# Output weights in places of their own, and the query weights split on GpSimd and VectorE in a decoder layer

### What is the reference?

```python
x = layernorm(x + self_attention(x))        # 32 heads of 16, rotary, causal, qkv 512 -> 1536, out 512 -> 512
x = layernorm(x + cross_attention(x, ctx))  # below
x = layernorm(x + base(x) + 2 * low_rank_experts(x))  # top 2 of 8, rank 16

def cross_attention(hidden, ctx):           # 4 x 256 rows of 512; ctx 4 x 64 rows of 512
    q = rmsnorm((hidden @ q_proj_w.T).reshape(B, Q, 32, 128).transpose(0, 2, 1, 3), q_norm_w)
    k = rmsnorm((ctx @ k_proj_w.T).reshape(B, KV, 8, 128).transpose(0, 2, 1, 3), k_norm_w)
    v = (ctx @ v_proj_w.T).reshape(B, KV, 8, 128).transpose(0, 2, 1, 3)
    k, v = repeat(k, 4), repeat(v, 4)
    attn = softmax(q @ k.T / sqrt(128) + mask)
    return (attn @ v).transpose(0, 2, 1, 3).reshape(B, Q, 4096) @ o_proj_w.T
```

### What was edited?

The output weights of cross attention get eight places of their own (`wo`), where later the folded products `vw` stand; the attention output `attT` moves onto the 2 KB of the bias tile `outbs`, and with that `att_columns(0)` waits for the residual sum (`o_res`). The query weights load into places that fall free early. GpSimd takes the key root first, then splits chunks 0 to 3, makes the residual sum, and splits chunk 4; VectorE splits chunks 5 to 7 in query rounds 2 to 4. The turn and the copy of the normed keys move from the end of the self attention into its round 2.

```diff
-SLOTS, HI_SLOTS = 7, 3
+SLOTS, WIDE = 10, 184
 
 OUT_LAG, XT_SLOTS = 5, 4
-QKV0, CV0, CK0, WO0, OUT0, WQ0, BASE0 = 0, 3, 5, 7, 15, 16, 24
+CV_SLOTS, CK_SLOTS, OUT_SLOT = (3, 4), (5, 6), 5
+WQ_SLOTS = ((0, 7), (1, 8), (2, 9), (3, 4), (10, 6), (0, 7), (1, 8), (2, 9))
+BASE_SLOTS = (5, 4)
+BY_POOL = 5
...
-        raw = [at(f"raw{s}", 8 * s, [P, KC, 512], F32) for s in range(SLOTS)]
-        low = [at(f"low{s}", 8 * s, [P, KC, 512], F32R) for s in range(SLOTS)]
-        high = [at(f"high{s}", 56 + 8 * s, [P, KC, 512], F32R) for s in range(HI_SLOTS)]
+        places = [8 * s for s in range(SLOTS)] + [WIDE]
+        raw = [at(f"raw{s}", kb, [P, KC, 512], F32) for s, kb in enumerate(places)]
+        part = [at(f"part{s}", kb, [P, KC, 512], F32R) for s, kb in enumerate(places)]
+        low, high = part[0:3], part[7:10]
+        wo = [at(f"wo{g}", 80 + 8 * g, [P, KC, 512], F32) for g in range(XG)]
...
-        attT = at("attT", 142, [P, KC, P], F32)
+        attT = at("attT", 162, [P, KC, P], F32)
...
-        WQ_BY_ACT = 2
-        BASE_HI, GATE_BANK = (XG - 1 - 2) % HI_SLOTS, 5
+        KEYS_ROUND, KEYS_BANK = 2, 1
+        GATE_BANK = 5
         X1_BANKS, X2_BANKS, BASE_BANKS, LOW_BANK = (3, 2), (0, 3), (2, 3), 4
 
-        def wq_high_done(g):
-            if g == WQ_BY_ACT:
-                return wq_hi_act, 1
-            return wq_hi, g + 1 - (g > WQ_BY_ACT)
+        def wq_low_done(g):
+            return (wq_lo, g + 1) if g < BY_POOL else (wq_lo_dve, g + 1 - BY_POOL)
...
+                load(CV_SLOTS[n], wvT[n], d_cv[n])
             for n in range(2):
-                load(CK0 + n, wkT[n])
-
-            freed = [(qkv_mm, 2), (qkv_mm, 3), (qkv_mm, 5), (cv_mm, 1), (cv_mm, 1), (ck_mm, 1), (ck_mm, 1)]
-            freed += [(vw_mm, 2 * g + 2) for g in range(XG)] + [(o_mm, 1)] + [(q_mm, g + 1) for g in range(XG)]
-            for g in range(XG):
-                sp.wait_ge(*freed[WO0 + g - SLOTS])
-                load(WO0 + g, woT[g])
-                if g == 2:
-                    sp.wait_ge(stk_mm, FILLS)
-                    sp.dma_start(xres[:], x).then_inc(d_late, 16)
-                    sp.dma_start(outbs[:], outb.partition_broadcast(P)).then_inc(d_late, 16)
-            sp.wait_ge(*freed[OUT0 - SLOTS])
-            load(OUT0, wout.rearrange("(k p) n -> p k n", p=P))
-            for g in range(XG):
-                sp.wait_ge(*freed[WQ0 + g - SLOTS])
-                load(WQ0 + g, wqT[g])
+                load(CK_SLOTS[n], wkT[n], d_ck[n])
+
+            load_wo(0)
+            sp.wait_ge(qkv_mm, 2)
+            load_wq(0)
+            load_wo(1)
+            sp.wait_ge(qkv_mm, 3)
+            load_wq(1)
+            sp.wait_ge(rope_done, 3)
+            load_wo(2)
+            sp.wait_ge(qkv_mm, 5)
+            load_wq(2)
+            sp.wait_ge(stk_mm, FILLS)
+            sp.dma_start(xres[:], x).then_inc(d_late, 16)
+            sp.dma_start(outbs[:], outb.partition_broadcast(P)).then_inc(d_late, 16)
+            sp.wait_ge(b_done, 5)
+            load_wo(3)
+            sp.wait_ge(cv_mm, 1)
+            load_wq(3)
+            for g in range(4, 7):
+                load_wo(g)
+            sp.wait_ge(ck_mm, 1)
+            load(OUT_SLOT, wout.rearrange("(k p) n -> p k n", p=P), d_wout)
+            sp.wait_ge(ck_tr, 1)
+            load_wo(7)
+            sp.wait_ge(s_mm, UNITS)
+            load_wq(4)
             sp.wait_ge(o_mm, 1)
+            load(BASE_SLOTS[0], baseT, d_base)
+            for g in range(BY_POOL, XG):
+                sp.wait_ge(q_mm, g + 1 - BY_POOL)
+                load_wq(g)
...
+            def split_queries(g):
+                raw_slot, high_slot = WQ_SLOTS[g]
+                pool.wait_ge(d_wq[g], 16)
+                pool.wait_ge(*((qkv_mm, 2), (qkv_mm, 3), (qkv_mm, 5), (cv_mm, 1), (ck_mm, 1))[g])
+                nc.gpsimd.tensor_copy(part[high_slot][:], raw[raw_slot][:]).then_inc(wq_hi, 1)
+                pool.wait_ge(wq_hi, g + 1)
+                minus(part[raw_slot][:], raw[raw_slot][:], part[high_slot][:]).then_inc(wq_lo, 1)
+
             pool.wait_ge(ck_ms, 1)
             root(cols(KR, 4), cols(KMS, 4), 4).then_inc(ck_r, 1)
-            pool.wait_ge(d_late, 16 * N_LATE)
-            nc.gpsimd.tensor_tensor(xres[:], xres[:], outbs[:], ALU.add).then_inc(o_res, 1)
+            for g in range(BY_POOL):
+                split_queries(g)
+                if g == BY_POOL - 2:
+                    pool.wait_ge(d_late, 16 * N_LATE)
+                    nc.gpsimd.tensor_tensor(xres[:], xres[:], outbs[:], ALU.add).then_inc(o_res, 1)
...
             def att_columns(w):
+                if w == 0:
+                    act.wait_ge(o_res, 1)
                 act.wait_ge(att_tr, w + 1)
                 copy(attT[:, w], ps[:, COLUMNS_BANK[w], 0:P]).then_inc(attT_sb, 1)
...
+                if u == KEYS_ROUND:
+                    keys_out()
                 if u in TO_COLUMNS:
                     att_columns(TO_COLUMNS[u])
...
-            chunk_here(act, WQ0 + WQ_BY_ACT)
-            act.wait_ge(qkv_mm, 5)
-            copy(high[WQ_BY_ACT % HI_SLOTS][:], raw[(WQ0 + WQ_BY_ACT) % SLOTS][:]).then_inc(wq_hi_act, 1)
             att_columns(W8 - 1)
             vw_high(VW_AFTER[1])
-            keys_out()
             vw_high(VW_AFTER[2])
...
-            def wq_high(g):
-                chunk_here(dve, WQ0 + g)
-                if g < HI_SLOTS:
-                    dve.wait_ge(qkv_mm, 5)
-                else:
-                    dve.wait_ge(q_mm, g - HI_SLOTS + 1)
-                nc.vector.tensor_copy(high[g % HI_SLOTS][:], raw[(WQ0 + g) % SLOTS][:]).then_inc(wq_hi, 1)
-
-            def wq_low(g):
-                s = (WQ0 + g) % SLOTS
-                dve.wait_ge(*wq_high_done(g))
-                tt(low[s][:], raw[s][:], high[g % HI_SLOTS][:].bitcast(F32), ALU.subtract).then_inc(wq_lo, 1)
+            def split_queries(g):
+                raw_slot, high_slot = WQ_SLOTS[g]
+                dve.wait_ge(d_wq[g], 16)
+                nc.vector.tensor_copy(part[high_slot][:], raw[raw_slot][:]).then_inc(wq_hi_dve, 1)
+                dve.wait_ge(wq_hi_dve, g + 1 - BY_POOL)
+                tt(part[raw_slot][:], raw[raw_slot][:], part[high_slot][:].bitcast(F32), ALU.subtract).then_inc(wq_lo_dve, 1)
...
-                if u == UNITS - 2:
-                    wq_high(0)
-                if u == UNITS - 1:
-                    wq_low(0)
             att_rows(W8 - 1)
             vw_low(VW_AFTER[0])
-            wq_high(1)
             vw_low(VW_AFTER[1])
...
-                if HI_SLOTS <= i + 2 < XG:
-                    wq_high(i + 2)
-                    wq_low(i + 2)
+                if BY_POOL <= i + 3 < XG:
+                    split_queries(i + 3)
...
-                chunk_here(pe, WO0 + g)
+                pe.wait_ge(d_wo[g], 16)
...
+                if u == KEYS_ROUND:
+                    pe.wait_ge(ck_nat, 1)
+                    context_turn(KEYS_BANK, knat).then_inc(ck_tr, 1)
```

More of the change, by code:

```diff
@@ L78, in decoder_layer @@
         rot = at("rot", 162, [P, 3, E], F32)
-        zeros = at("zeros", 92, [P, 512], BF16)
+        zeros = at("zeros", 164, [P, 512], BF16)
         stk = [at(f"stk{t}", 112 + 8 * t, [P, H, STK], F32R) for t in range(3)]
@@ L113, in decoder_layer @@
         cen2 = at("cen2", 164, [P, E], F32)
-        sum1 = at("sum1", 190, [P, E], F32)
+        sum1 = at("sum1", 192, [P, E], F32)
         sum2 = at("sum2", 192, [P, E], F32)
@@ L147, in decoder_layer @@
             sem, ("d_x", "d_x2", "d_bq", "d_rope", "d_ident", "d_bv", "d_late", "d_ffn", "d_out"))
-        d_slot = [sem(f"d_slot{s}") for s in range(SLOTS)]
-        d_part = [[sem(f"d_part{n}_{k}") for k in range(KC)] for n in range(CV0)]
+        d_cv, d_ck = ([sem(f"d_{name}{n}") for n in range(2)] for name in ("cv", "ck"))
+        d_wo, d_wq = ([sem(f"d_{name}{g}") for g in range(XG)] for name in ("wo", "wq"))
+        d_wout, d_base = sem("d_wout"), sem("d_base")
+        d_part = [[sem(f"d_part{n}_{k}") for k in range(KC)] for n in range(3)]
         x_hi, x_lo, w_hi, w_lo, w_lo_last, dve_consts, pool_consts = map(
@@ L164, in decoder_layer @@
         x1_tr, x1_hi, x1_lo, x1_done = map(sem, ("x1_tr", "x1_hi", "x1_lo", "x1_done"))
-        wq_hi, wq_hi_act, wq_lo, q_mm, qn_sb, q_sq, q_ms, q_r = map(
-            sem, ("wq_hi", "wq_hi_act", "wq_lo", "q_mm", "qn_sb", "q_sq", "q_ms", "q_r"))
+        wq_hi, wq_hi_dve, wq_lo, wq_lo_dve, q_mm, qn_sb, q_sq, q_ms, q_r = map(
+            sem, ("wq_hi", "wq_hi_dve", "wq_lo", "wq_lo_dve", "q_mm", "qn_sb", "q_sq", "q_ms", "q_r"))
         qt_mm, qt_sb, sc_mm, sc_sb, xp_max, xp_exp, xp_rec, xp_norm = map(
@@ L180, in heads @@
             return ap.rearrange("p (a b) -> p a b", a=n)
-        def chunk_here(eng, n):
-            eng.wait_ge(d_slot[n % SLOTS], 16 * (n // SLOTS + (n % SLOTS >= CV0)))
         def part_here(eng, n, k):
@@ L266, in _, with load, load_wo, load_wq @@
         def _(sp):
-            def load(n, src):
```

(86 more changed lines are left out.)

### Where does the old version spend its time?

One profiled execution on the slowest core, in us unless ns is written; L12 is line 12 of the kernel. 1 busy time (PEld: TensorE's weight loads), 2 busy tenths in 40 slices (PEclk: granted clock), 3 DMA queues, 4 the chain that ended last, 5 costly groups with the idle time before them and its releaser, 6 DMA issues.

```text
span 155.4 us, 2496 instructions; the slowest of 8 cores (153.2 to 155.4 us)
## 1 busy us (share of the span) xinstructions
PE 134.3 (86%) x837; PEld 90.4 (58%) x837; DVE 112.2 (72%) x217; ACT 85.3 (55%) x294; POOL 35.8 (23%) x34
## 2 busy tenths in 40 slices
PE   6299856999999999999999889779969999698850
PEld 2068444885344445344533578569768989596740
DVE  0186999667043787767699999999999349937852
ACT  3364363565458878888465355755855777331100
POOL 8004439430002300000000009422422222000801
PEclk9959977999999999999999999987999999999999
DMA  3989968999997999998957699784000000000002
GB/s 82 234 238 314 230 168 339 354 331 333 335 265 271 339 331 330 318 344 328 299 211 228 192 255 293 202 223 168 4 2 0 4 0 0 2 0 0 4 0 68
DMA packets 8940, 29.68 MB, mean 191 GB/s; under 512 B 1888, under 2 KB 3040, under 8 KB 6240
## 3 DMA queue, kind: packets, MB, share of 16 engines
q1 hardware_dynamic: 8784, 29.40, 60.4%
q10 hardware_dynamic: 144, 0.13, 0.3%
HBM read 29.26 MB, written 0.26 MB: 190 GB/s over the span
## 4 chain that ended last, share of the span: by engine, by line
PE 40%; DVE 22%; DMA 14%; SPq 8%; issue 8%; POOL 3%; ACT 3%; POOLq 1%; DVEq 0%
PE ps L912 10%; DMA maskx<-in_mask 8%; PE ps L1044 8%; DVE low L712 6%; DMA raw<-in_wqT 6%; SPq L278 5%; PE ps L957 5%; PE ps L1175 5%; PE ps L1121 4%; DVE high L707 3%; DVE xprob L797 3%; PE ps L1002 2%; PE ps L931 2%; PE ps L1030 2%; SPq L295 2%
## 5 line engine op out<-in xcount | busy, mean ns | idle before, releaser
L335 POOL TENSOR_TENSOR small<-small 128x4 f32<-128x4 f32 (+1 forms) x12 | 16.9, 1411 | 96.7 <-DVE small L789 65.0
L1121 PE MATMUL ps<-high,x1T 128*128 128x512 f32 x64 | 24.2, 421 | 1.0 <-DVE low L712 0.7
L931 PE MATMUL ps<-high,xs 128*128 128x512 f32 x40 | 15.8, 464 | 4.7 <-ACT high L406 3.4
L712 DVE TENSOR_TENSOR low<-raw,high 128x2048 fp32r<-128x2048 f32 x8 | 18.3, 2289 | 0.2
L1044 PE MATMUL ps<-raw,vTx 128*64 128x512 f32 x64 | 17.0, 616 | 0.0
L459 ACT ACTIVATE prob<-ps,small 128x256 f32<-128x256 f32 x32 | 14.7, 481 | 1.4 <-DVE small L668 1.4
L1121 PEld LDWEIGHTS ps<-high,x1T 128*128 128x128 f32 x64 | 12.3, 193 | 3.9 <-issue 1.6
L406 ACT ACTIVATE high<-raw 128x512 fp32r<-128x512 f32 (+1 forms) x13 | 9.5, 730 | 9.1 <-DMA raw<-in_wqkv 8.3
L675 DVE COPY probT<-ps 128x512 f32<-128x512 f32 x8 | 5.5, 691 | 11.8 <-PE ps L912 11.8
L931 PEld LDWEIGHTS ps<-high,xs 128*128 128x128 f32 x40 | 8.9, 221 | 8.2 <-ACT high L406 4.7
L1175 PE MATMUL ps<-vw,xprobT 128*128 128x256 f32 x96 | 13.2, 288 | 0.0
(11 more groups left out here) (142 smaller groups left out, 261.5 us busy)
## 6 DMA issues: line engine op xcount, KB each, us to landing
raw<-in_woT SPq DMA_DIRECT2D x8, 1024.0 KB, 16.7
raw<-in_wqT SPq DMA_DIRECT2D x8, 1024.0 KB, 10.4
raw<-in_wqkv SPq DMA_DIRECT2D x12, 256.0 KB, 8.1
raw<-in_wvT SPq DMA_DIRECT2D x2, 1024.0 KB, 15.0
raw<-in_wkT SPq DMA_DIRECT2D x2, 1024.0 KB, 19.7
raw<-in_wout SPq DMA_DIRECT2D x1, 1024.0 KB, 14.9
raw<-in_baseT SPq DMA_DIRECT2D x1, 1024.0 KB, 12.8
qkvbs<-in_qkvb SPq DMA_DIRECT2D x3, 256.0 KB, 9.0
```

The lines of the kernel that those rows point to most:

```text
L335: return nc.gpsimd.tensor_tensor(dst, src, cols(MHALF, n), ALU.pow)
L712: tt(low[s][:], raw[s][:], high[g % HI_SLOTS][:].bitcast(F32), ALU.subtract).then_inc(wq_lo, 1)
L931: last = mm(ps[:, t, :], xs[a][:, k, own], (high, low)[b][n][:, k], start=k == i == 0, stop=k == KC - 1 and i == 2)
L1121: last = mm(ps[:, g % 2, :], x1T[a][:, k], w[:, k], start=first and n == 0, stop=final and n == len(ks) * len(passes) - 1)
```

### How long did it take before?

| | before |
|---|---|
| median of 2 timed runs | 156.92 us (156.36 to 157.47) |
| the profiled execution | 157.21 us, span of its slowest core 155.4 us |
| busy PE, DVE, ACT, POOL | 86%, 72%, 55%, 23% of the span |
| VectorE high part of a 128x2048 chunk (L707), low part (L712) | 1.22 us, 2.29 us |
| GpSimd residual sum xres + outbs (L379) | starts at 51.30 us, 1.27 us |
| ScalarE high part of chunk 2 (L406) | starts at 80.05 us, 1.91 us, 0.71 us of waiting for the load ahead of it |
| first sum of layer norm 1 on VectorE (L717) | starts at 83.34 us |

### What was predicted before the run?

ScalarE's in-order wait for GpSimd's late residual sum was taken to bound the kernel: 156.9 us before + 24 delay - 7 given back + 1 for the clock = 175 us, range 168 to 186 us.

### Did it help?

The edit cost 10.9% of the run time.

The kernel after the change takes 174.03 us (median of 11 runs, 173.05 to 175.24), the kernel before 157.16 us (median of 10). The ratio is 1.109, with a 95% interval of 1.105 to 1.113: slower by 11%. The forecast was 175 us, from 168 to 186.

A forecast was written before the change was run, and what follows sets the result against it.

The forecast's parts named there:

- the sum becomes a gate: Self attention round 3: ScalarE's first att_columns, reached at 57.85 us before, must wait for GpSimd's residual sum behind four splits.
- The release at about 82 us, a delay of 24 us: On GpSimd: key root ends at 49.45 us, then four splits (30 to 32 us) and the sum (1.3 us).
- the cost of a split: On GpSimd, per query chunk: subtraction 5.1 us plus copy 2 to 3 us, 7.5 to 8 us in all.
- About 1.5 us given back ahead of the query rounds: Between last attention rounds and layer norm: VectorE, free of the splits of chunks 0 to 2, gives back about 1.5 us.
- About 1 us for a clock that falls: TensorE: its clock falls in the long idle time, adding 1 us.
- Five to six us given back in the query rounds: Query rounds: VectorE, free of five splits, gives back 5 to 6 us; TensorE had waited 2.0 and 1.3 us.
- The way to no slowdown that the forecast weighed: GpSimd splits at VectorE's speed, release about 70 us, 12 us delay, 12 given back: 157 us; chance within 2% 0.03.

### Why was the prediction right?

The main cause of the 16.9 us is a wait of 18.06 us on ScalarE, the same on all eight cores within 0.02 us. The attention tile now lies on the bias tile, so ScalarE's first copy into it in round 3 of the self attention waits for the residual sum, and GpSimd makes that sum only behind four splits of query weights: it ended at 77.2 us instead of 52.6 us. ScalarE is in order, so the exponentials of round 4 and all engines behind them stood still. With the sum ahead of the splits, the loads in the order of need, and the split of chunk 4 held back until layer norm 1 was centred, the kernel took 158.2 us, 1.006 times the time before. All the splits still ran on the engines where the change puts them. So about 16 of the 16.9 us hang on the order on GpSimd and in the load queue, not on splitting on GpSimd as such. The move of the sum alone, from behind chunk 3 to behind chunk 0, brought back about 11 us of them (163.1 us).

Point by point:

- That the sum becomes a gate and that the wait is paid in full: right. In the trace the windows with and without the wait add up to the difference of the spans.
- The release at about 82 us, a delay of 24 us: too long. It came at 77.2 us on the slowest core and the wait was 18.06 us. The step that missed was the cost of a split, taken as 7.5 to 8 us and measured as 6.4 us (1.89 us for the copy and 4.5 us for the subtraction). The forecast took the subtraction as four times the 1.28 us of one of 128x512, which gives 5.1 us, where a single one of four times the width took 4.5 us; and it took the copy as 2 to 3 us, where it took 1.89 us. The Trainium skill's GPSIMD Engine Reference, in "Performance versus the Vector engine", states 4497 ns for a `tensor_tensor` add of 2048 fp32 elements on GpSimd and 2293 ns on VectorE; the traces of the kernels after and before agree, with 4.49 to 4.56 us and 2.29 us.
- A later arrival at the gate was not in the sum: 1.3 us between the two slowest cores, 0.8 us in the mean of all cores. The copy of the turned keys, now in round 2, takes 0.68 us on ScalarE; that it is the reason is not shown.
- About 1.5 us given back ahead of the query rounds: 0.4 us came between the two slowest cores, 0.5 us in the mean of all. On the slowest core TensorE was busy for 18.13 of the 18.44 us of that stretch before the change, so the splits there held up little.
- About 1 us for a clock that falls: right. TensorE's granted clock was 0.52 in the 5.3 us after the wait, about its lower level (1.2 of 2.4 GHz). There, a group of four `wo` products took 1.98 us instead of 1.08 us, and the next two rounds took 10.58 us instead of 9.29 us (0.9 to 1.9 us more, by core).
- Five to six us given back in the query rounds: 3.4 us came. The forecast counted all of TensorE's waits for the norm and its slower matmuls as time to be won; the rows that it names for the slower matmuls do not show them, the granted clock of 0.57 on that core from 103 to 106 us does. The slower matmuls cost nothing: the granted clock fell on four of the eight cores before the change and stayed at 1.00 on the other four, and the rounds from their start to their last group of query products took 41.9 us on all eight. VectorE paced them: before the change, once it had copied the first turned block, its timeline shows no idle stretch until about 120 us, on any core. Of TensorE's waits on the cores whose clock stayed, those of 1.98 us for the norm and 0.7 us for the low part went, and two stayed as they were (1.15 and 1.55 us). Three of the eight splits stayed on VectorE, in rounds 2, 3 and 4, 3.5 us each, and in those rounds VectorE still ran without a gap. Norming ahead of the split did not help: with the sum made early in both kernels, it took 1.053 instead of 1.035 times before, and TensorE waited 4.4 us for other VectorE work. So the amount of work left on VectorE is the likely limit there; no run took it off.
- The way to no slowdown that the forecast weighed, GpSimd splitting as fast as VectorE (3.5 us) and the wait bound by a load near 65 us: it did not happen. A split took 6.4 us, and GpSimd took up the fourth chunk at 69.5 us without a wait for its load.

The two sizes that missed, 5 to 6 us too much delay and 3 to 4 us too much given back, lie on opposite sides of the sum; that, with the later arrival of 1.3 us, is why 175 us stands so close to 174.0 us. The mechanism was forecast, the closeness was partly luck.

One thing the forecast left open was whether the gate is the whole matter. It is the whole of the measured loss, but it also hid other costs, which show once it is gone. With the attention tile elsewhere, no gate, and the sum still behind four splits, the kernel took 168.4 us. TensorE then waited up to 3.6 us for output weights that the early query loads had pushed back. The centring of layer norm 1 took 5.64 us instead of 0.62 us, under a split that this edit had itself made start at that moment.

### What carries over to other kernels?

A tile laid over another inherits the wait for the other's last reader; before placing it, look at what the engine that reads last has ahead of that read in its list, here 26 us of work ahead of a 1.3 us sum. Small results that others wait for go first on a slow engine, bulk work behind them, and the same holds for the load queue: 3 MB of weights issued ahead of a 256 KB bias tile made it land at 58 to 63 us, by core, instead of at 51 us or earlier. When one long wait explains a loss, expect to get back less than its length, because loads and other engines have caught up during it: of 18.06 us, shortened to between 2.5 and 7.3 us, about 11 us came back.

### What did the runs show of the hardware?

VectorE's centring (in and out in on-chip memory, two instructions of 128x256, 0.62 us by itself) was held up while GpSimd ran an instruction of 1.9 or 4.5 us on on-chip memory. Over the traces of all eight kernels, it took 0.61 or 0.62 us on the 19 cores where no split ran beside it, among them all 16 of the kernels before and after. On the 45 cores where one did, it took 0.78 to 5.80 us, by how much of GpSimd's instruction was left, and it ended 0.14 to 0.42 us behind the end of that instruction. On the core where it took 5.80 us, TensorE's wait for the first half ended at 85.01 us, 0.2 us behind the end of GpSimd's copy at 84.81 us, and its wait for the second half ended at 89.59 us, 0.2 us behind the end of GpSimd's subtraction at 89.38 us. The Trainium skill's "SBUF — State Buffer", in "SBUF: two separate sides", describes this as a port pair of VectorE and GpSimd that is locked for a whole instruction, so that the later one fully blocks; by that rule the hold lasts until GpSimd's instruction ends, and the traces agree, with the 0.14 to 0.42 us between the two ends.

Not every VectorE instruction was held. Beside the same subtraction of GpSimd that held the centring for 2.93 us, VectorE's sum of TensorE's result (`ps`) and the residual (128x256) took 0.43 us, its low part of a folded product, again out of `ps` (128x512), 0.69 us, and its mean (128x1) 0.21 us; without a split beside them they took 0.42, 0.69 and 0.21 us.

GpSimd's subtraction of 128x2048 suffered little from busy neighbours: it took 4.49 to 4.56 us in the kernel after the change, the shorter ones while all others were idle, and at most 4.62 us in any trace here. Its shorter instructions were less even: a subtraction of 128x512 in the kernel before took between 1.28 and 1.85 us, by core and place, for a reason that is not shown.

In the long wait no engine but GpSimd and the loads worked. TensorE's granted clock was 0.52 in the first 5.3 us after it and 1.00 in the 5.3 us behind those.
